# A graph network's count matrix in blocks of 256 destinations instead of 320

## The chip, the cores and the metric

One core of a Trainium2 chip runs the whole program. The metric is the device time of one execution in microseconds; lower is better.

## The reference, cut to what matters

Four layers work on the same graph of 12500 nodes and 412500 edges, sorted by destination. Three of them are sums over edges that need only how many edges lead from each source to each destination; the first and third are linear in the rows that are summed:

```python
# layer 0: gradient of a two-layer graph convolution, both hops over src -> dst
agg = jax.ops.segment_sum(h[src], dst, num_segments=N)
...
dH = jax.grad(H_total)(x)          # sums over dst -> src as well
# layer 2: mean of the neighbours
msgs = x[edge_src]
summed = jax.ops.segment_sum(msgs, edge_dst, num_segments=n)
neigh_mean = summed / jnp.maximum(cnt, 1.0)[:, None]
```

Layers 1 (a tensor product per edge) and 3 (attention) gather rows edge by edge.

## The kernel before, in words

Nodes are padded to 12800, seen as 100 slots of 128 partitions. The kernel first looks at the edges and takes the ordered path; what follows is that path.

**The count matrix.** `build_adjacency` (tiles named ba_) makes the dense matrix F of counts, source (partition and slot) by destination, in bf16, 327.7 MB in HBM. Two neighbouring destinations are a window; a window's at most 128 edges lie on the partitions. For 16 windows (a group) VectorE makes two one-hot tensors, `hp` (partition of the source) and `hm` (slot of the source and which of two destinations), in two buffers each; TensorE multiplies them, one product per window, 8 windows into one PSUM unit, two units in turn. Each unit is evicted into the block `blk`, two buffers: most by ScalarE, those listed in `MINE` by VectorE, which does it after the one-hots of the next group. A finished block of `DB` destinations is one store to `F0` or `F1`. GpSimd scatters degrees at the same time.

**Its three uses.** `adjacency_product` multiplies rows by F: SP reads a block in pieces (10 pieces, five buffers in the first use, tiles d_, called d0 here; 4 pieces and four buffers in the third, d2), TensorE does one product per slot with `DB` columns, ScalarE copies the result. In d0 a side job runs, `DegreeSums`: one-hot tensors of `JB` steps on VectorE, `JB` small products on TensorE after pieces 2, 5 and 8 of each block.

`adjacency_transposed_product` (tiles tp_) multiplies by the transpose. For each of five groups of 20 slots it goes through all destinations in chunks of 128: `turn` transposes 20 tiles of 128 x 128 into PSUM, ScalarE and VectorE copy them out to `flip`, and `add` multiplies them with `low`, the rows of that chunk, into a PSUM sum. TensorE's order is turn(c), add(c-1), with ten chunks unrolled in one round and ten rounds in a group. SP fetches tiles when `taken` tells that one is free: two tiles, each of two blocks side by side, so of five chunks.

Every phase ends in a barrier of all engines, so a phase's end is a sum of what its slowest engine did. The phases run in the order build, degree weights, d0, a row phase, transposed product, the two edge loops with d2 between them.

Everything at module level and in these functions that has BW, DB, BLOCKS or JB in it follows from the edit without a changed line: G = BW // WB groups per block, the length of pieces, the columns of a product, and the side job's groups.

Of the kernel before, what the change touches and what calls it, by code (L numbers as in the profile page):

```python
# [15 lines left out]
BF16 = mybir.dt.bfloat16  # L16
# [5 lines left out]
P = 128  # L22
D = 32
N = 12500
NB = 100
NP = P * NB
# [27 lines left out]
HEAD = 16  # L54
HROWS, HCOLS = 124, EP // HEAD // 124
WG = WINS // P
BW = 160
DB = BW * WD
BLOCKS = NP // DB
WB = 16  # L60
ZC = 3 * D
JB = 27
JS = 3 * JB
SG = 20
FP16 = mybir.dt.float16
# [2041 lines left out]
def build_adjacency(nc, m):  # L2107
# [1 line left out]

    G, UNIT, LEN = BW // WB, WB // 2, NB * WD  # L2110
    UNITS = 2 * G
    MINE = (6, 16)
    with Phase(nc, "ba") as ph:
        line = ph.sb("line", [P, LEN], BF16)
        pairs = ph.sb("pairs", [P, 2, 2, BW, 2], BF16)
# [3 lines left out]
        ps = [ph.ps(f"ps{u}", [P, UNIT, 256]) for u in range(2)]  # L2119
        names = ("lines", "dv", "hot", "made", "put")  # L2120
        lines, dv, hot, made, put = (ph.sem(k) for k in names)
        kept = [ph.sem(f"kept{u}") for u in range(2)]
# [19 lines left out]
        @block.vector  # L2142
        def _(dve):
            v = nc.vector
            n = Steps()
            link = linker(dve, dv, n)
            dve.wait_ge(lines, 1)
            with dve.Fori(0, BLOCKS // 2) as i:
                n.enter(i, 2)
                for b in range(2):  # L2150
                    at = bass.ds((i * 2 + b) * BW, BW)
                    for k, of in enumerate((m["key1"], m["key2"])):
                        last = v.tensor_copy(pairs[:, b, k, :, :], of[:, at][:, :, None].to_broadcast([P, BW, 2]))
                    link(last)
                    for g in range(G):
                        r, steps = g % 2, slice(WB * g, WB * g + WB)
                        dve.wait_ge(made, i * (2 * UNITS) + b * UNITS + 2 * g + 2)
                        one_hots(v, line, hp[:, r, :, :], pairs[:, b, 0, steps, :], P)
                        one_hots(v, line, hm[:, r, :, :], pairs[:, b, 1, steps, :], LEN).then_inc(hot, 1)
                        if 2 * (g - 1) in MINE:  # L2160
                            j = 2 * (g - 1)
                            dve.wait_ge(stored[b], i * 16 + 16)
                            dve.wait_ge(made, i * (2 * UNITS) + b * UNITS + j + 5)
                            evict(v.tensor_copy, b, j)
            n.leave(BLOCKS // 2)
# [65 lines left out]
def adjacency_product(nc, m, name, parts, width, Z, R=4, pieces=4, job=None):  # L2231


    PIECE = NB // pieces
    USES = pieces // R
    with Phase(nc, name) as ph:
        tiles = ph.sb("tiles", [P, R, PIECE, DB], BF16)
        ps = [ph.ps(f"ps{b}", [P, 512]) for b in range(2)]
        taken, kept = ph.sem("taken"), ph.sem("kept")
        landed = [ph.sem(f"landed{r}") for r in range(R)]  # L2240
        side = job(nc, m, ph) if job else None
        block = ph.ctx.enter_context(nc.Block())

        @block.sync
        def _(sp):
            with sp.Fori(0, BLOCKS // 2) as i:
                for b in range(2):
                    for r in range(pieces):
                        sp.wait_ge(taken, i * (2 * pieces) + b * pieces + r + 1)
                        sp.dma_start(tiles[:, r % R, :, :], m[f"F{b}"][bass.ds(i, 1), :, r * PIECE:(r + 1) * PIECE, :]  # L2250
                                     .rearrange("o p s d -> p (o s) d")).then_inc(landed[r % R], 16)

        @block.tensor
        def _(pe):
            pe.sem_inc(taken, R)
            if side:
                side.begin(pe)
            with pe.Fori(0, BLOCKS // 2) as i:
                for b in range(2):
                    pe.wait_ge(kept, i * 2 + b + 1)  # L2260
                    for r in range(pieces):
                        pe.wait_ge(landed[r % R], i * (32 * USES) + 16 * (b * USES + r // R + 1))
                        for k in range(PIECE):
                            s = r * PIECE + k
                            last = nc.tensor.matmul(ps[b][0:width, 0:DB], parts[:, s, 0:width], tiles[:, r % R, k, :],  # L2265
                                                    start=(s == 0), stop=(s == NB - 1))
                        last.then_inc(taken, 1)
                        if side and r in (2, 5, 8):
                            side.products(pe, i, b, (2, 5, 8).index(r))
            if side:  # L2270
                side.finish(pe)

        @block.scalar
        def _(act):
            act.sem_inc(kept, 2)
            with act.Fori(0, BLOCKS // 2) as i:
                for b in range(2):
                    act.wait_ge(taken, i * (2 * pieces) + (b + 1) * pieces + R)
                    nc.scalar.copy(Z[0:width, bass.ds((i * 2 + b) * DB, DB)], ps[b][0:width, 0:DB]).then_inc(kept, 1)
            act.wait_ge(kept, BLOCKS + 2)  # L2280

        if side:
            @block.vector
            def _(dve):
                side.one_hot_rows(dve)
# [138 lines left out]
def adjacency_transposed_product(nc, m, parts):  # L2424


    W, SB = 3 * D, 2 * DB
    CH = SB // P
    SUPER = NP // SB
    UNITS = ((0, 8), (8, 8), (16, 4))  # L2430
    FIT = 512 // W
    with Phase(nc, "tp") as ph:
        tiles = ph.sb("tiles", [P, 2, SG, SB], BF16)
        low = ph.sb("low", [P, 2, CH, W], BF16)
        flip = ph.sb("flip", [P, 2, SG * P], BF16)
        identb = ph.sb("identb", [P, P], BF16)
        zb = ph.sb("zb", [P, 4 * P], BF16)
# [3 lines left out]
        ready, given, used, taken, done, emptied, dv = (ph.sem(k) for k in names)  # L2441
        turned = [ph.sem(f"turned{u}") for u in range(3)]
        kept = [ph.sem(f"kept{u}") for u in range(3)]
        landed = [ph.sem(f"landed{b}") for b in range(2)]
        block = ph.ctx.enter_context(nc.Block())
        GROUPS, ROUND = NB // SG, SUPER // 2
        PER = 2 * CH

        def evict(eng, copy, c, u, base):
            first, size = UNITS[u]  # L2450
# [4 lines left out]
        @block.sync  # L2455
        def _(sp):
            for g in range(GROUPS):
                with sp.Fori(0, ROUND) as i:
                    for b in range(2):
                        sp.wait_ge(taken, i * 2 + (g * SUPER + b + 1))  # L2460
                        for h in range(2):
                            sp.dma_start(tiles[:, b, :, h * DB:(h + 1) * DB],
                                         m[f"F{h}"][bass.ds(i * 2 + b, 1), :, g * SG:(g + 1) * SG, :]
                                         .rearrange("o p s d -> p (o s) d")).then_inc(landed[b], 16)

        @block.vector
        def _(dve):
# [4 lines left out]
            for g in range(GROUPS):  # L2472
                with dve.Fori(0, ROUND) as i:
                    for c in range(PER):
                        if c % CH == 0:
                            b = c // CH
                            dve.wait_ge(used, i * PER + (g * ROUND * PER + c + 1))
                            v.tensor_copy(low[:, b, :, :], parts[:, bass.ds((i * 2 + b) * CH, CH), 0:W]).then_inc(given, 1)
                        evict(dve, v.tensor_copy, c, 1, i * PER + g * ROUND * PER)
                        if c % 2 == 0:  # L2480
                            evict(dve, v.tensor_copy, c, 2, i * PER + g * ROUND * PER)
                dve.wait_ge(done, g + 1)
                at = slice(g * SG, (g + 1) * SG)
                agg = m["agg"][:, at, :]
                sums = agg.rearrange("p (k t) f -> p k t f", k=SG // FIT)
                part = [acc[:, :, 0:FIT * W].rearrange("p k (t r f) -> p k t r f", t=FIT, r=3)[:, :, :, r, :] for r in range(3)]
                for k in range(SG // FIT):
                    link(v.tensor_copy(sums[:, k, :, :], part[0][:, k, :, :]))
                for r in (1, 2):
                    for k in range(SG // FIT):  # L2490
                        link(v.tensor_tensor(sums[:, k, :, :], sums[:, k, :, :], part[r][:, k, :, :], ALU.add))
                dve.sem_inc(emptied, 1)
                link(v.tensor_tensor(agg, agg, m["dinv"][:, at][:, :, None].to_broadcast([P, SG, D]), ALU.mult))
                link(v.tensor_tensor(m["X"][:, at, :], m["X"][:, at, :], agg, ALU.add))
# [10 lines left out]
        @block.tensor  # L2505
        def _(pe):
            mm = nc.tensor.matmul
            pe.sem_inc(taken, 2)
            pe.sem_inc(used, 2)
            pe.wait_ge(ready, 2)  # L2510
            for g in range(GROUPS):
# [4 lines left out]
                with pe.Fori(0, ROUND) as i:  # L2516
                    base = g * ROUND * PER

                    def turn(c):
                        b, ch = c // CH, c % CH  # L2520
                        if ch == 0:
                            pe.wait_ge(landed[b], i * 32 + (g * ROUND * 32 + 32))
                        for u, (first, size) in enumerate(UNITS):
                            if g or c:
                                pe.wait_ge(kept[u], i * PER + (base + c))
# [5 lines left out]
                    def add(c):  # L2531
                        b, ch = c // CH, c % CH
                        if ch == 0:
                            pe.wait_ge(given, i * 2 + (g * SUPER + b + 1))
                        for u in range(3):
                            pe.wait_ge(kept[u], i * PER + (base + c + 1))
                        for t in range(SG):
# [278 lines left out]
```

## Time and profile before

| | |
|---|---|
| median of 3 runs | 14196.54 us (14194.12 to 14197.45) |
| the profiled execution | 14233.85 us, span 14232.1 us |
| build, first to last store | 722.7 to 2009.5 us |
| d0, first issue to last product | 2100.6 to 2892.9 us |
| transposed product, first issue to last transpose | 3007.4 to 4174.3 us |
| d2, first issue to last product | 8806.9 to 9579.4 us |
| busy in the span | VectorE 8380.0, GpSimd 6942.6, TensorE 6025.5, ScalarE 3001.1 us |

Durations and starts come from the one profiled execution; the median is of executions without a profile. In a timeline, instructions of one engine overlap a little, so the distance of two starts, not the duration, is what an instruction costs in a row of its like. KB are 1024 bytes, MB and GB are powers of ten.

### The profile page before, as it was taken

The numbers are of one execution on the slowest core, as the hardware profiler recorded it, in microseconds if no ns is written. First come the engines' busy times: TensorE is split into PE (matmuls) and PEld (weight loads), VectorE is DVE, ScalarE is ACT, GpSimd is POOL, SyncE is SP. The second block draws the span as 40 slices with busy tenths as digits, with TensorE's granted clock in tenths as the row PEclk, the third lists the DMA queues.
The fourth block names the chain that finished last, engine by engine and source line by source line (L and its number), as shares of the span: only waits on it lengthen the run. The fifth ranks groups of instructions, "written<-read, shape, count | busy, mean of one in ns | idle before, by whom it ended". The sixth has DMA issues, their size and how long they took to land. (4 is left out here: it accounts for less than half of the span.)

```text
span 14232.1 us, 145085 instructions
## 1 busy us (share of the span) xinstructions
PE 6025.5 (42%) x50009; PEld 4324.5 (30%) x50009; DVE 8380.0 (59%) x10647; ACT 3001.1 (21%) x3296; POOL 6942.6 (49%) x7014
## 2 busy tenths in 40 slices
PE   4355549988864555555555552772000000000000
PEld 3344437778862222222222221661000000000000
DVE  8899987744447999999999992001222222222222
ACT  0178750035541111111111110001111111111110
POOL 4121000000007777777777762003777777777775
PEclk9899989989987888888888886995555555555555
DMA  5155559979971111111111112990122222222221
GB/s 225 42 248 245 248 238 417 417 208 279 286 221 37 38 38 42 40 38 38 39 43 38 38 34 111 428 389 22 50 54 54 54 51 56 51 56 51 56 51 29
DMA packets 919581, 1814.93 MB, mean 128 GB/s; under 512 B 155188, under 2 KB 744658, under 8 KB 891346
## 3 DMA queue, kind: packets, MB, share of 16 engines
q1 hardware_dynamic: 676578, 1529.12, 29.4%
q0 software_dynamic: 224928, 175.95, 7.4%
q10 hardware_dynamic: 18000, 108.97, 1.9%
q8 instruction: 34, 0.56, 0.0%
q14 instruction: 41, 0.34, 0.0%
HBM read 1300.87 MB, written 512.64 MB: 127 GB/s over the span
## 5 line engine op out<-in xcount | busy, mean ns | idle before, releaser
L865 POOL DMA_INDIRECT fp_g<-HT,fp_ix x3224 | 3210.4, 996 | 3235.5 <-DMA fp_ix<-src 2222.4
L865 POOL DMA_INDIRECT atf_g<-KV,atf_ix x3224 | 3051.1, 946 | 1002.9 <-issue 983.4
L1492 PE MATMUL fp_psW<-fp_v,fp_hid 128*128 128x512 f32 x3224 | 1815.1, 646 | 1868.4 <-DVE fp_p L1562 1864.6
L1904 PE MATMUL acf_psT<-ident,acf_pad 128*128 128x128 f32 x3 | 0.9, 439 | 4231.4 <-DVE acf_pad L1865 4231.4
L1810 DVE TENSOR_TENSOR atf_prod<-atf_qo,atf_g 128x1664 f32<-128x1664 f32 x62 | 117.3, 1892 | 2018.9 <-DMA atf_g<-KV,atf_ix 2018.7
L2265 PE MATMUL d_ps<-d_tiles,parts 128*96 128x320 bf16 x8000 | 1175.2, 301 | 304.3 <-DMA d_tiles<-F 304.3
L1492 PEld LDWEIGHTS fp_psW<-fp_v,fp_hid 128*128 128x128 f32 x3224 | 583.8, 202 | 2325.0 <-issue 1722.6
L1904 PEld LDWEIGHTS acf_psT<-ident,acf_pad 128*128 128x128 f32 x3 | 0.5, 212 | 4232.6 <-DVE acf_pad L1865 4232.6
L2128 ACT CAST ba_blk<-ba_ps 128x1600 bf16<-128x1600 f32 x720 | 1058.8, 1570 | 399.0 <-PE ba_ps L2178 399.0
L2265 PEld LDWEIGHTS d_ps<-d_tiles,parts 128*96 128x96 bf16 x8000 | 942.9, 123 | 504.6 <-DMA d_tiles<-F 402.0
L1562 DVE TENSOR_TENSOR fp_p<-fp_psW,fp_vp 128x256 f32<-128x256 f32 x2418 | 1040.8, 486 | 0.0
L2178 PE MATMUL ba_ps<-ba_hm,ba_hp 128*128 128x200 bf16 x6400 | 752.0, 270 | 576.9 <-DVE ba_hm L2009 193.8
L1545 DVE TENSOR_REDUCE fp_pq<-fp_p 128x128 f32<-128x1024 f32 x806 | 974.3, 1209 | 0.0
L1441 ACT ACTIVATE fp_hid<-fp_psH,fp_c 128x256 f32<-128x256 f32 x806 | 373.7, 473 | 2647.2 <-PE fp_psH L1479 2647.2
L2453 DVE COPY tp_flip<-tp_tr 128x1024 bf16<-128x1024 bf16 x750 | 428.6, 599 | 642.9 <-PE tp_tr L2527 642.9
L2178 PEld LDWEIGHTS ba_ps<-ba_hm,ba_hp 128*128 128x128 bf16 x6400 | 573.6, 105 | 755.2 <-DVE ba_hm L2009 361.1
L2453 ACT COPY tp_flip<-tp_tr 128x1024 bf16<-128x1024 bf16 x750 | 628.6, 872 | 559.9 <-PE tp_tr L2527 559.7
L2009 DVE TENSOR_TENSOR ba_hm<-ba_line,ba_pairs 128x3200 bf16<-128x3200 bf16 x400 | 726.6, 1816 | 0.0
L2527 PE MATMUL tp_tr<-tp_identb,tp_tiles 128*128 128x128 bf16 x10000 | 653.9, 222 | 105.9 <-DMA tp_tiles<-F 87.9
L1806 DVE TENSOR_TENSOR_SCAN atf_qo<-atf_same,atf_qm 128x848 f32<-128x848 f32 x124 | 232.2, 1918 | 753.7 <-ACT atf_qm L1773 753.7
L1494 PE MATMUL fp_psW<-fp_b2p,fp_ones 128*128 128x512 bf16 x1612 | 638.4, 396 | 0.0
L2527 PEld LDWEIGHTS tp_tr<-tp_identb,tp_tiles 128*128 128x128 bf16 x10000 | 583.5, 99 | 125.7 <-issue 82.9
(365 smaller groups left out, 10367.5 us busy)
## 6 DMA issues: line engine op xcount, KB each, us to landing
F<-ba_blk SPq DMA_DIRECT2D x40, 8000.0 KB, 20.7
d_tiles<-F SPq DMA_DIRECT2D x400, 800.0 KB, 8.1
tp_tiles<-F SPq DMA_DIRECT2D x200, 1600.0 KB, 11.0
d_tiles<-F SPq DMA_DIRECT2D x160, 2000.0 KB, 15.4
SC<-atf_rows ACTq DMA_DIRECT2D x62, 884.0 KB
EX<-hw_zero SPq DMA_DIRECT2D x64, 806.0 KB
fp_ef<-in_efT SPq DMA_DIRECT2D x62, 832.0 KB, 4.6
fp_g<-HT,fp_ix POOLq DMA_INDIRECT x3224
```

The source lines that it names most:

```text
L865: pool.indirect_dma_start(out=g[:, b, c, :], out_offset=None, in_=table, in_offset=bass.IndirectOffsetOnAxis(ap=ix[:, b, c:c + 1], axis=0) ...
L1441: nc.scalar.activation(hid[:, lb % 2, :], psH[lb % 2][:, 0:2 * P], ACT.Relu, bias=c1[:, 0:1]).then_inc(relued, 1)
L1492: nc.tensor.matmul(two, hid[:, k, h * P:(h + 1) * P], v2[:, :, :].rearrange("p r w -> p (r w)"), start=True, stop=False)
L1494: last = nc.tensor.matmul(two, ones[:, :], b2p[:, :, :].rearrange("p r w -> p (r w)"), start=False, stop=True)
L1545: v.tensor_reduce(pq[:, :, c:c + Q, :], p2[:, k, :, :, :].rearrange("p x r (o j) -> p x (r o) j", o=MUL), AX, ALU.add).then_inc(summed, 1)
L1562: last = v.tensor_tensor(p2[:, k, 1 + x, :, :].rearrange("p r (o j) -> p r o j", o=MUL), psW[k][:, :, 192:256].rearrange("p r (o j) -> p r ...
L2009: return v.tensor_tensor(to.rearrange("p k (w o) -> p k w o", o=2), line[:, None, 0:width].rearrange("p k (w o) -> p k w o", o=2).to_broad ...
L2128: return copy(blk[:, b, :, d0:d0 + UNIT * WD].rearrange("p s (w d) -> p w s d", d=WD), ps[j % 2][:, :, 0:LEN].rearrange("p w (s d) -> p w ...
L2178: last = nc.tensor.matmul(ps[u][:, w, 0:LEN], hp[:, g % 2, s, :], hm[:, g % 2, s, :], start=True, stop=True)
L2265: last = nc.tensor.matmul(ps[b][0:width, 0:DB], parts[:, s, 0:width], tiles[:, r % R, k, :], start=(s == 0), stop=(s == NB - 1))
L2453: copy(flip[:, c % 2, first * P:(first + size) * P], tr[u][:, 0:size * P]).then_inc(kept[u], 1)
L2527: last = nc.tensor.transpose(tr[u][:, t * P:(t + 1) * P], tiles[:, b, first + t, ch * P:(ch + 1) * P], identb[:, :])
```

## The change

Blocks hold 128 windows (256 destinations) instead of 160 (320), so there are 50 instead of 40, each of 8 groups; the side job's groups have 22 steps instead of 27. VectorE evicts one unit of a block's 16 instead of two of 20. `F0` holds the first 25 blocks and `F1` the last 25, instead of even and odd ones. A tile of the transposed product is one block, a single run per partition in SBUF, and five are in flight; the ten chunks of a round are five tiles of two.

```
--- before.py
+++ after.py
@@ -54,12 +54,12 @@
 HEAD = 16
 HROWS, HCOLS = 124, EP // HEAD // 124
 WG = WINS // P
-BW = 160
+BW = 128
 DB = BW * WD
 BLOCKS = NP // DB
 WB = 16
 ZC = 3 * D
-JB = 27
+JB = 22
 JS = 3 * JB
 SG = 20
 FP16 = mybir.dt.float16
@@ -2109,7 +2109,7 @@
 
     G, UNIT, LEN = BW // WB, WB // 2, NB * WD
     UNITS = 2 * G
-    MINE = (6, 16)
+    MINE = (6,)
     with Phase(nc, "ba") as ph:
         line = ph.sb("line", [P, LEN], BF16)
         pairs = ph.sb("pairs", [P, 2, 2, BW, 2], BF16)
@@ -2148,7 +2148,7 @@
             with dve.Fori(0, BLOCKS // 2) as i:
                 n.enter(i, 2)
                 for b in range(2):
-                    at = bass.ds((i * 2 + b) * BW, BW)
+                    at = bass.ds((i + b * (BLOCKS // 2)) * BW, BW)
                     for k, of in enumerate((m["key1"], m["key2"])):
                         last = v.tensor_copy(pairs[:, b, k, :, :], of[:, at][:, :, None].to_broadcast([P, BW, 2]))
                     link(last)
@@ -2276,7 +2276,7 @@
             with act.Fori(0, BLOCKS // 2) as i:
                 for b in range(2):
                     act.wait_ge(taken, i * (2 * pieces) + (b + 1) * pieces + R)
-                    nc.scalar.copy(Z[0:width, bass.ds((i * 2 + b) * DB, DB)], ps[b][0:width, 0:DB]).then_inc(kept, 1)
+                    nc.scalar.copy(Z[0:width, bass.ds((i + b * (BLOCKS // 2)) * DB, DB)], ps[b][0:width, 0:DB]).then_inc(kept, 1)
             act.wait_ge(kept, BLOCKS + 2)
 
         if side:
@@ -2424,14 +2424,13 @@
 def adjacency_transposed_product(nc, m, parts):
 
 
-    W, SB = 3 * D, 2 * DB
-    CH = SB // P
-    SUPER = NP // SB
+    W, R = 3 * D, 5
+    CH = DB // P
     UNITS = ((0, 8), (8, 8), (16, 4))
     FIT = 512 // W
     with Phase(nc, "tp") as ph:
-        tiles = ph.sb("tiles", [P, 2, SG, SB], BF16)
-        low = ph.sb("low", [P, 2, CH, W], BF16)
+        tiles = ph.sb("tiles", [P, R, SG, DB], BF16)
+        low = ph.sb("low", [P, R, CH, W], BF16)
         flip = ph.sb("flip", [P, 2, SG * P], BF16)
         identb = ph.sb("identb", [P, P], BF16)
         zb = ph.sb("zb", [P, 4 * P], BF16)
@@ -2441,10 +2440,10 @@
         ready, given, used, taken, done, emptied, dv = (ph.sem(k) for k in names)
         turned = [ph.sem(f"turned{u}") for u in range(3)]
         kept = [ph.sem(f"kept{u}") for u in range(3)]
-        landed = [ph.sem(f"landed{b}") for b in range(2)]
-        block = ph.ctx.enter_context(nc.Block())
-        GROUPS, ROUND = NB // SG, SUPER // 2
-        PER = 2 * CH
+        landed = [ph.sem(f"landed{b}") for b in range(R)]
+        block = ph.ctx.enter_context(nc.Block())
+        GROUPS, ROUND = NB // SG, BLOCKS // R
+        PER = R * CH
 
         def evict(eng, copy, c, u, base):
             first, size = UNITS[u]
@@ -2455,12 +2454,11 @@
         @block.sync
         def _(sp):
             for g in range(GROUPS):
-                with sp.Fori(0, ROUND) as i:
-                    for b in range(2):
-                        sp.wait_ge(taken, i * 2 + (g * SUPER + b + 1))
-                        for h in range(2):
-                            sp.dma_start(tiles[:, b, :, h * DB:(h + 1) * DB],
-                                         m[f"F{h}"][bass.ds(i * 2 + b, 1), :, g * SG:(g + 1) * SG, :]
+                for h in range(2):
+                    with sp.Fori(0, ROUND // 2) as i:
+                        for b in range(R):
+                            sp.wait_ge(taken, i * R + (g * BLOCKS + h * (BLOCKS // 2) + b + 1))
+                            sp.dma_start(tiles[:, b, :, :], m[f"F{h}"][bass.ds(i * R + b, 1), :, g * SG:(g + 1) * SG, :]
                                          .rearrange("o p s d -> p (o s) d")).then_inc(landed[b], 16)
 
         @block.vector
@@ -2475,7 +2473,7 @@
                         if c % CH == 0:
                             b = c // CH
                             dve.wait_ge(used, i * PER + (g * ROUND * PER + c + 1))
-                            v.tensor_copy(low[:, b, :, :], parts[:, bass.ds((i * 2 + b) * CH, CH), 0:W]).then_inc(given, 1)
+                            v.tensor_copy(low[:, b, :, :], parts[:, bass.ds((i * R + b) * CH, CH), 0:W]).then_inc(given, 1)
                         evict(dve, v.tensor_copy, c, 1, i * PER + g * ROUND * PER)
                         if c % 2 == 0:
                             evict(dve, v.tensor_copy, c, 2, i * PER + g * ROUND * PER)
@@ -2505,7 +2503,7 @@
         @block.tensor
         def _(pe):
             mm = nc.tensor.matmul
-            pe.sem_inc(taken, 2)
+            pe.sem_inc(taken, R)
             pe.sem_inc(used, 2)
             pe.wait_ge(ready, 2)
             for g in range(GROUPS):
@@ -2519,7 +2517,7 @@
                     def turn(c):
                         b, ch = c // CH, c % CH
                         if ch == 0:
-                            pe.wait_ge(landed[b], i * 32 + (g * ROUND * 32 + 32))
+                            pe.wait_ge(landed[b], i * 16 + (g * ROUND * 16 + 16))
                         for u, (first, size) in enumerate(UNITS):
                             if g or c:
                                 pe.wait_ge(kept[u], i * PER + (base + c))
@@ -2531,7 +2529,7 @@
                     def add(c):
                         b, ch = c // CH, c % CH
                         if ch == 0:
-                            pe.wait_ge(given, i * 2 + (g * SUPER + b + 1))
+                            pe.wait_ge(given, i * R + (g * BLOCKS + b + 1))
                         for u in range(3):
                             pe.wait_ge(kept[u], i * PER + (base + c + 1))
                         for t in range(SG):
```

## Rows read from the trace of the kernel before

**Rows 1.** The page: what all queues moved in each of the 40 slices of 356 us
```profile
GB/s 225 42 248 245 248 238 417 417 208 279 286 221 37 38 38 42 40 38 38 39 43 38 38 34 111 428 389 22 50 54 54 54 51 56 51 56 51 56 51 29
```

**Rows 2.** Stretches: build, d0, transposed product, d2; columns: PE, PEld, DVE, ACT, POOL busy; PEclk, DMA share, GB/s
```profile
722.60:2009.40 1286.80, 730.86 (x6232) 557.44 (x6230) 1274.31 (x931) 1032.01 (x702) 157.91 (x87) 0.91 0.59 248
2110.00:2880.00 770.00, 706.74 (x7099) 600.56 (x7098) 613.08 (x469) 16.46 (x39) 0.00 (x0) 1.00 1.02 417
3007.40:4176.50 1169.10, 1037.47 (x20037) 1006.00 (x20038) 479.23 (x908) 628.64 (x750) 0.00 (x0) 0.97 1.04 281
8825.00:9550.00 725.00, 545.41 (x3794) 454.12 (x3793) 0.00 (x0) 16.04 (x38) 0.00 (x0) 1.00 1.01 428
```

**Rows 3.** Tile ba_blk (ns min/median/max, first and last start us), and its stores on the page
```profile
L2128 ACT CAST ba_blk<-ba_ps x720: 1493/1566/1683, 689.7 to 2007.7; 128x1600 bf16<-128x1600 f32 x180
L2128 DVE CAST ba_blk<-ba_ps x80: 1811/1815/1819, 699.8 to 2002.8; 128x1600 bf16<-128x1600 f32 x80
...
L2201 SPq DMA_DIRECT2D F<-ba_blk x40: 332/332/360, 722.7 to 2009.5; - x40
...
F<-ba_blk SPq DMA_DIRECT2D x40, 8000.0 KB, 20.7
```

**Rows 4.** Timeline of VectorE in the build: start us, duration us, instruction
```profile
1210.91 1.81 DVE L2128 CAST ba_blk<-ba_ps 128x1600 bf16<-128x1600 f32 x1
1212.65 0.55 DVE L2153 COPY ba_pairs<-key 128x320 bf16 x2
1213.33 1.23 DVE L2009 TENSOR_TENSOR ba_hp<-ba_line,ba_pairs 128x2048 bf16<-128x2048 bf16 x1
...
1216.21 1.22 DVE L2009 TENSOR_TENSOR ba_hp<-ba_line,ba_pairs 128x2048 bf16<-128x2048 bf16 x1
```

**Rows 5.** Timeline of ScalarE in the build; in brackets the idle time before, and its releaser
```profile
1214.41 11.71 ACT L2128 CAST ba_blk<-ba_ps 128x1600 bf16<-128x1600 f32 x8 [2.59 <-PE ba_ps L2178]
1227.07 1.52 ACT L2128 CAST ba_blk<-ba_ps 128x1600 bf16<-128x1600 f32 x1 [0.95 <-PE ba_ps L2178]
```

**Rows 6.** Timeline of TensorE in the transposed product: a round's end and start, a group's end
```profile
3452.62 1.28 PE L2527 MATMUL tp_tr<-tp_identb,tp_tiles 128*128 128x128 bf16 x20
3453.74 1.01 PE L2538 MATMUL tp_acc<-tp_low,tp_flip 128*128 128x96 bf16 x20
3454.91 1.01 PE L2538 MATMUL tp_acc<-tp_low,tp_flip 128*128 128x96 bf16 x20 [0.16 <-ACT tp_flip L2453]
3455.76 1.28 PE L2527 MATMUL tp_tr<-tp_identb,tp_tiles 128*128 128x128 bf16 x20
3457.47 1.29 PE L2527 MATMUL tp_tr<-tp_identb,tp_tiles 128*128 128x128 bf16 x20 [0.43 <-ACT tp_flip L2453]
...
3477.92 1.03 PE L2549 MATMUL tp_acc<-tp_zb 128*128 128x512 bf16 x4
...
3489.18 1.01 PE L2538 MATMUL tp_acc<-tp_low,tp_flip 128*128 128x96 bf16 x20
```

**Rows 7.** Waits from 3000 to 4185 us: total us, times, longest
```profile
PE tp_tr L2527 <- DMA tp_tiles<-F: 87.9, 57, 12.7
```

**Rows 8.** Tiles tp_tiles, then d_tiles in d0, then in d2 (columns as in rows 3)
```profile
L2527 PE MATMUL tp_tr<-tp_identb,tp_tiles x10000: 219/219/314, 3022.2 to 4174.3; 128*128 128x128 bf16 x197
...
L2462 SPq DMA_DIRECT2D tp_tiles<-F x200: 372/2650/6528, 3007.4 to 4152.8; - x100
...
L2265 PE MATMUL d_ps<-d_tiles,parts x4000: 297/299/499, 2104.8 to 2892.9; 128*96 128x320 bf16 x191
...
L2250 SPq DMA_DIRECT2D d_tiles<-F x400: 332/333/357, 2100.6 to 2882.8; - x134
...
L2265 PE MATMUL d_ps<-d_tiles,parts x4000: 299/299/502, 8815.2 to 9579.4; 128*96 128x320 bf16 x191
...
L2250 SPq DMA_DIRECT2D d_tiles<-F x160: 332/333/1397, 8806.9 to 9560.6; - x160
```

**Rows 9.** Timeline of TensorE in d2: the 25 products of one piece
```profile
9303.46 3.60 PE L2265 MATMUL d_ps<-d_tiles,parts 128*96 128x320 bf16 x25 [1.20 <-DMA d_tiles<-F]
```

More of the change, by code:

```diff
@@ L56 @@
 WG = WINS // P
-BW = 160
+BW = 128
 DB = BW * WD
@@ L61 @@
 ZC = 3 * D
-JB = 27
+JB = 22
 JS = 3 * JB
@@ L2111, in build_adjacency @@
     UNITS = 2 * G
-    MINE = (6, 16)
+    MINE = (6,)
     with Phase(nc, "ba") as ph:
@@ L2150, in _ @@
                 for b in range(2):
-                    at = bass.ds((i * 2 + b) * BW, BW)
+                    at = bass.ds((i + b * (BLOCKS // 2)) * BW, BW)
                     for k, of in enumerate((m["key1"], m["key2"])):
@@ L2278, in _ @@
                     act.wait_ge(taken, i * (2 * pieces) + (b + 1) * pieces + R)
-                    nc.scalar.copy(Z[0:width, bass.ds((i * 2 + b) * DB, DB)], ps[b][0:width, 0:DB]).then_inc(kept, 1)
+                    nc.scalar.copy(Z[0:width, bass.ds((i + b * (BLOCKS // 2)) * DB, DB)], ps[b][0:width, 0:DB]).then_inc(kept, 1)
             act.wait_ge(kept, BLOCKS + 2)
@@ L2424, in adjacency_transposed_product @@
 def adjacency_transposed_product(nc, m, parts):
-    W, SB = 3 * D, 2 * DB
-    CH = SB // P
-    SUPER = NP // SB
+    W, R = 3 * D, 5
+    CH = DB // P
     UNITS = ((0, 8), (8, 8), (16, 4))
@@ L2432, in adjacency_transposed_product @@
     with Phase(nc, "tp") as ph:
-        tiles = ph.sb("tiles", [P, 2, SG, SB], BF16)
-        low = ph.sb("low", [P, 2, CH, W], BF16)
+        tiles = ph.sb("tiles", [P, R, SG, DB], BF16)
+        low = ph.sb("low", [P, R, CH, W], BF16)
         flip = ph.sb("flip", [P, 2, SG * P], BF16)
@@ L2443, in adjacency_transposed_product @@
         kept = [ph.sem(f"kept{u}") for u in range(3)]
-        landed = [ph.sem(f"landed{b}") for b in range(2)]
+        landed = [ph.sem(f"landed{b}") for b in range(R)]
         block = ph.ctx.enter_context(nc.Block())
-        GROUPS, ROUND = NB // SG, SUPER // 2
-        PER = 2 * CH
+        GROUPS, ROUND = NB // SG, BLOCKS // R
+        PER = R * CH
         def evict(eng, copy, c, u, base):
@@ L2457, in _ @@
             for g in range(GROUPS):
[L2458 to L2463, printed above, removed]
+                for h in range(2):
+                    with sp.Fori(0, ROUND // 2) as i:
+                        for b in range(R):
+                            sp.wait_ge(taken, i * R + (g * BLOCKS + h * (BLOCKS // 2) + b + 1))
+                            sp.dma_start(tiles[:, b, :, :], m[f"F{h}"][bass.ds(i * R + b, 1), :, g * SG:(g + 1) * SG, :]
                                          .rearrange("o p s d -> p (o s) d")).then_inc(landed[b], 16)
@@ L2477, in _ @@
                             dve.wait_ge(used, i * PER + (g * ROUND * PER + c + 1))
-                            v.tensor_copy(low[:, b, :, :], parts[:, bass.ds((i * 2 + b) * CH, CH), 0:W]).then_inc(given, 1)
+                            v.tensor_copy(low[:, b, :, :], parts[:, bass.ds((i * R + b) * CH, CH), 0:W]).then_inc(given, 1)
                         evict(dve, v.tensor_copy, c, 1, i * PER + g * ROUND * PER)
@@ L2507, in _ @@
             mm = nc.tensor.matmul
-            pe.sem_inc(taken, 2)
+            pe.sem_inc(taken, R)
             pe.sem_inc(used, 2)
@@ L2521, in turn @@
                         if ch == 0:
-                            pe.wait_ge(landed[b], i * 32 + (g * ROUND * 32 + 32))
+                            pe.wait_ge(landed[b], i * 16 + (g * ROUND * 16 + 16))
                         for u, (first, size) in enumerate(UNITS):
@@ L2533, in add @@
                         if ch == 0:
-                            pe.wait_ge(given, i * 2 + (g * SUPER + b + 1))
+                            pe.wait_ge(given, i * R + (g * BLOCKS + b + 1))
                         for u in range(3):
```

## The prediction

> **What bounds the kernel now.** I read the page first, for where transfers run hard [rows 1], then one stretch for each stage the edit touches [rows 2], then in each stage the thing that waits for nothing. Four stages make or use the count matrix, and the edit touches all of them: the build, the degree product (d0), the transposed product, and the mean layer's product (d2). The two edge loops from 4180 us to 8760 us and from 9600 us on have no changed line in them.
>
> In the build VectorE is busy 1274.31 of 1286.80 us, ScalarE 1032.01, the queues 0.59 [rows 2]: VectorE sets the pace. In both products the queues are full (share 1.01 and 1.02) at 417 and 428 GB/s while TensorE is busy 92% and 75% [rows 2]. In the transposed product the queues are just as full (1.04), but move only 281 GB/s, and TensorE's transposes waited for tiles 57 times, 87.9 us [rows 2, 7]. SP's 200 issues take 2.65 us by their median [rows 8], 530 of 1169 us, so issuing is not what is slow.
>
> **The build.** A block of 160 windows holds ten groups, two VectorE evictions and one pair of key copies. By start times [rows 4]: a group of one-hots lasts 1216.21-1213.33 = 2.88 us, an eviction 1212.65-1210.91 = 1.74, the copies 0.68. 10 x 2.88 + 2 x 1.74 + 0.68 = 32.96 us; the stores give (2009.5-722.7)/39 = 32.99 us per block [rows 3], so hardly anything is stall. A block of 128 has eight groups, one eviction, and the copies, which I leave at 0.68: 23.04 + 1.74 + 0.68 + 0.03 = 25.5 us. 50 x 25.5 - 40 x 32.99 = -45 us. It is 30 evictions fewer (80 to 50) at 1.74, and ten pairs of copies more. The last store stands alone at the end: 20.7 us for 8000 KB [rows 3], for 6400 KB by proportion 16.6, so -4. **Build: -49 us.**
>
> That holds if ScalarE keeps up. Its back-to-back eviction takes 11.71/8 = 1.464 us [rows 5], two per group 2.93 against VectorE's 2.88: it falls back 0.05 us per group, 0.4 over the eight groups from one VectorE eviction to the next instead of 0.25 over five. What hides it is the 2.59 us for which it sits idle after each VectorE eviction [rows 5], and that VectorE needs only the product of two groups back. Queued behind a late ScalarE would be TensorE's unit, the store, and VectorE's next group. If the cover were gone: 15 x the isolated duration, 1.566 [rows 3], plus the idle 2.59 + 0.95 of today [rows 5] makes 27.03 us per block, stage 50 x 27.03 = 1352, +76 us against my sum. Lower end 0, upper +76; I take 0, as the idle is six times the drift.
>
> **The transposed product.** Work is unchanged: 500 chunks of 20 transposes and 20 products, ten chunks to a round, 50 rounds. Three things change: a tile is a whole SBUF run of 20 x 256 x 2 = 10240 bytes instead of pieces of 640 (the old tile put two blocks side by side, so its rows were cut); five tiles of two chunks are in flight instead of two of five; the count copies `low` go from 100 to 250.
>
> A round without waiting for data, from [rows 6]: first to second turn 1.71 us; eight times 1.12 + 0.85 from turn to add to turn, 15.76; last turn to add 1.12; to the last add 1.17; to the next round 0.85. Together 20.6 us, 50 times 1031. At each of four group borders from the closing products at 3477.92 to the first add at 3489.18 there are 11.26 us where a round has 1.71 + 1.12 = 2.83: 4 x 8.4 = 34. The first tile lands earlier: in d0 800 KB took 2100.6 to 2104.8, 4.2 us; in d2 2000 KB 8806.9 to 8815.2, 8.3 [rows 8]; for 1280 KB between them 5.8, where the old pair of 1600 KB took 3007.4 to 3022.2, 14.8. So the last add ends at 3007.4 + 5.8 + 1031 + 34 = 4078 instead of 4176.5 [rows 2]. **-98 us.** The 87.9 us of waits name nearly the same sum from the other side: what goes is those waits and the slow transposes after them.
>
> Can the queues deliver? Fit one run's time on one of 16 queues as a fixed part plus bytes: 6400 bytes at 417 GB/s are 0.2456 us, 16000 at 428 are 0.5981, so 36.7 ps per byte and 10.5 ns a run. For 640 bytes that predicts 301 GB/s; measured 281. So the run length explains most of the low rate. For 10240 it gives 424 GB/s; a round needs 6.55 MB in 20.6 us, 318 GB/s. There is room, and a wait that vanishes makes TensorE the bound at 20.6 us, nothing else: ScalarE is busy 629 and VectorE 479 of 1169. The 150 extra `low` copies go before an eviction on VectorE, which is busy 41% of the stage; bounds 0 and, at the nearest row's 0.55/2 us [rows 4] with each in the path, 41 us; I take 0. TensorE reads six more waits a round (landed, given), all met when it comes to them; the 0.85 us from add to turn already hold three such waits and no gap [rows 6], so 0.
>
> The Trainium skill, "DMA: Bandwidth & Descriptors", Specifications, puts the least size for line rate at 512 bytes. By that rule 640-byte runs are at full rate already; the trace disagrees, with 281 GB/s at a queue share of 1.04.
>
> **The two products.** They are bound by transfers, of the same 327.7 MB each. Runs shrink, 6400 to 5120 bytes and 16000 to 12800. By the same fit, 0.1986 and 0.4806 us a run: 64000/16 runs take 794 us against 786, 25600/16 take 769 against 766. Shorter first and last pieces give back 1 us and 2. **d0 +7, d2 +1.** Bounds for both together: 0 (the rates stay) and +15 (the fixed part is 13 ns a run, as the line through 281 GB/s at 640 bytes has it). TensorE: 25 matmuls of 320 columns start over (3.60-0.30)/24 = 137.5 ns apart [rows 9]; 20 transposes of 128 columns over 1.12 us are 56 ns; in between, 256 columns are 110 ns. 5000 x 0.110 = 4000 x 0.1375: no change, hidden under the transfers. On VectorE d0's one-hots go from 120 groups of 27 steps to 150 of 22. VectorE is busy 613 of 770 us there [rows 2]; even if a group did not get shorter at all, a quarter more is 766, and still fits. Hidden; the cover is thin only at that end.
>
> The same skill, "SBUF — State Buffer", The DMA setup-cost knee, charges about 2 us to every transfer. Unhidden, d0's 100 more transfers would cost 200 us by that figure. The trace has d0's 800 KB pieces at one per 1.97 us (ten are 8.19 MB, at 417 GB/s), less than that fixed part and the bytes together, so with five in flight it is hidden.
>
> **Sum.** -49 - 98 + 7 + 1 = -139 us. The profiled execution took 14233.85 (span 14232.1), so 14095 for its like; the median of the plain runs is 14196.54, 37 lower. The part of those 37 us that sits in the transfer-bound stages can't be seen, so I shade the gain by 2 and take 14196.5 - 137 = 14060.
>
> **The rivals.**
> (a) Both gains as summed, 14030 to 14090: 0.72.
> (b) The waits for tiles are shorter without the profiler, all 37 us of the difference lying in the transposed product: 14097. For it, the stage is at the queues' limit; against it, nothing shows where the 37 us lie. 0.08.
> (c) ScalarE becomes the bound of the build, +76: 14136. The drift per group is real; the idle speaks against it. 0.07.
> (d) The low rate of the transposed product is not from the runs but from the place read (a fifth of each row), and stays 281 GB/s: 327.7 MB are 1166 us, only the first tile's 9 us are won: 14196.5 - 49 - 9 + 8 = 14147. The fit's 301 speaks against it. 0.06. The 512-byte rule of the Trainium skill ("DMA: Bandwidth & Descriptors", Specifications) would come out at this time.
> (e) Slower: the evictions of the build write pieces of two elements at a step of 512 bytes instead of 640. If that step is dearer, ScalarE binds: a block of 28.2 us eats all 137 us, which is an eviction of (28.2-3.54)/15 = 1.64 us back to back instead of 1.464, 12% more; at 20% a block takes 29.9 us and the time is 14280. No row shows such a step. 0.03.
> (f) The build's evictions on VectorE were not what it waited for, and the rates don't move: 14190, 0.02. Better than 14030 (queues and starts gain more): 0.02.
>
> **How the numbers follow.** Within 0.2% (28 us) a measurement of this kernel can't be told from no change. Faster has (a) to (d) and the better case, 0.95; same 0.02; slower 0.03. The range for 8 in 10 takes (a), (b) and their surroundings: 14028 to 14115; (c) and (d) lie outside.
>
> **What would show it.** Build: stores 25.5 us apart, VectorE's evictions 50, ScalarE's idle after one still above 1 us. Transposed product: issue to last add near 1071 us, no wait for tiles but the first of each group, rate near 306 GB/s with queue share clearly under 1. d0 and d2: 412 and 426 GB/s, spans +7 and +1. I am wrong if turns still wait for transfers, if VectorE's one-hots in the build wait for products, or if an eviction on either engine takes longer than 1.57 or 1.82 us.

## The result, and the profile after

| | before | after |
|---|---|---|
| median of 4 | 14195.33 us (14190.87 to 14197.45) | 14060.14 us (14057.39 to 14065.78) |
| profiled span | 14232.1 us | 14057.3 us |

The ratio is 0.9906, 95% interval 0.9894 to 0.9919: 135 us less, where 137 were forecast.

The stretches of [rows 2] in the changed kernel (columns as there, behind the stretch and its length):

```profile
714.30:1971.90 1257.60, 756.77 (x6264) 564.45 (x6261) 1234.16 (x926) 1076.05 (x735) 164.46 (x90) 0.90 0.60 255
2070.00:2840.00 770.00, 715.00 (x8072) 657.61 (x8071) 624.89 (x586) 17.68 (x48) 0.00 (x0) 1.00 1.02 414
2969.80:4038.90 1069.10, 1019.39 (x20038) 996.89 (x20039) 502.89 (x1058) 628.25 (x750) 0.00 (x0) 0.99 0.86 307
8660.00:9390.00 730.00, 554.20 (x4729) 505.69 (x4728) 0.00 (x0) 17.64 (x48) 0.00 (x0) 1.00 1.01 426
```

d0 and d2 move 414 and 426 GB/s instead of 417 and 428 [rows 2]. The transposed product moves 307, with a queue share of 0.86 instead of 1.04, and TensorE is busy 95% of it. Its transposes waited for tiles twice, 8.8 us, where they had waited 57 times [rows 7].

First and last starts, answering to [rows 3, 8]: the stores of the build, then tp_tiles, then d_tiles in d0 and in d2:

```profile
L2201 SPq DMA_DIRECT2D F<-ba_blk x50: 332/332/359, 714.3 to 1972.0; - x50
...
L2525 PE MATMUL tp_tr<-tp_identb,tp_tiles x10000: 218/219/315, 2975.8 to 4036.4; 128*128 128x128 bf16 x197
...
L2461 SPq DMA_DIRECT2D tp_tiles<-F x250: 332/333/442, 2969.8 to 4016.3; - x125
...
L2265 PE MATMUL d_ps<-d_tiles,parts x5000: 270/273/450, 2063.5 to 2856.4; 128*96 128x256 bf16 x193
...
L2250 SPq DMA_DIRECT2D d_tiles<-F x500: 332/333/1275, 2059.0 to 2848.3; - x167
...
L2265 PE MATMUL d_ps<-d_tiles,parts x5000: 272/273/446, 8645.8 to 9415.6; 128*96 128x256 bf16 x193
...
L2250 SPq DMA_DIRECT2D d_tiles<-F x200: 332/333/377, 8639.5 to 9400.5; - x100
```

From these and their partners in [rows 3, 8], in us:

| stage | before | after | moved | forecast |
|---|---|---|---|---|
| build, per block (stores' distance) | 32.99 | 25.67 | | 25.5 |
| build, to the last store's landing | 2030.2 | 1988.7 | -41.5 | -49 |
| d0, first issue to last product | 792.3 | 797.4 | +5.1 | +7 |
| transposed product, first issue to last transpose | 1166.9 | 1066.6 | -100.3 | -98 |
| d2, first issue to last product | 772.5 | 776.1 | +3.6 | +1 |

They sum to -133. The two profiled spans differ by 175; the rest lies where no line changed: from the last transpose to d2's first issue 4632.6 us became 4603.1, from d2's last product to the end 4652.7 became 4641.7. The twelve kernels of the experiments have 4601 to 4605 and 4639 to 4642 there. So the profiled execution of before was some 40 us slow in its edge loops, which accounts for the 37 us between it and its median.

Why the build gave 7 us less than forecast is seen on VectorE and ScalarE (VectorE's waits in the build: total us, times, longest; then timelines, in brackets idle time and releaser):

```profile
DVE ba_hp L2009 <- PE ba_ps L2178: 9.3, 26, 3.4
```

```profile
1241.09 1.23 DVE L2009 TENSOR_TENSOR ba_hp<-ba_line,ba_pairs 128x2048 bf16<-128x2048 bf16 x1
...
1244.29 1.23 DVE L2009 TENSOR_TENSOR ba_hp<-ba_line,ba_pairs 128x2048 bf16<-128x2048 bf16 x1 [0.25 <-PE ba_ps L2178]
...
1259.92 1.23 DVE L2009 TENSOR_TENSOR ba_hp<-ba_line,ba_pairs 128x2048 bf16<-128x2048 bf16 x1 [3.43 <-PE ba_ps L2178]
```
```profile
1239.75 2.97 ACT L2128 CAST ba_blk<-ba_ps 128x1600 bf16<-128x1600 f32 x2 [2.71 <-PE ba_ps L2178]
...
1255.39 4.34 ACT L2128 CAST ba_blk<-ba_ps 128x1600 bf16<-128x1600 f32 x3 [3.69 <-DMA F<-ba_blk]
```

The group at 1241.09 takes 3.20 us to the next instead of 2.88: VectorE waits for the product of two groups back, which came late after its own eviction. It does so in every second block, 25 times by 0.17 to 0.26 us, and once for 3.43 us, behind a store that landed late and held ScalarE for 3.69. The kernel before has no such wait. The prediction had named it as a sign of being wrong.

What the blocks with a wait have apart is TensorE's clock. Stretches after VectorE's eviction of 1210.95 (no wait follows), up to the next eviction, and after that one, of 1236.26 (columns as in [rows 2]); then TensorE's first 16 products after each:

```profile
1213.50:1216.70 3.20, 2.80 (x18) 2.20 (x17) 3.20 (x4) 2.66 (x2) 0.00 (x0) 0.50 0.60 256
1216.90:1237.20 20.30, 11.33 (x106) 8.21 (x104) 20.18 (x16) 19.11 (x14) 5.97 (x2) 1.00 0.61 161
1237.40:1244.00 6.60, 5.41 (x32) 4.26 (x32) 6.46 (x5) 4.03 (x3) 0.04 (x1) 0.50 0.88 248
```
```profile
1212.91 2.42 PE L2178 MATMUL ba_ps<-ba_hm,ba_hp 128*128 128x200 bf16 x16 [2.72 <-DVE ba_blk L2128]
1238.22 2.82 PE L2178 MATMUL ba_ps<-ba_hm,ba_hp 128*128 128x200 bf16 x16 [2.74 <-DVE ba_blk L2128]
```

TensorE is granted 0.50, 1.2 GHz of its 2.4, around each pause of 2.7 us that VectorE's eviction makes. In every second block this lasts twice as long, its products take 2.82 us instead of 2.42, and VectorE's wait follows. The kernel before has stretches as long (0.50 from 1048.6 to 1055.2 us) and no wait, and no experiment changed the clock by itself. So this goes with the wait; that it is the cause is not shown.

### The profile page after: what moved, and what is told of

Read it like the earlier page. It is cut to its first block and busy times, and to the rows that moved or that the text cites. A ratio compares the mean times of both kernels' runs of the same rounds, so it can differ in the third digit from the quotient of the medians.

```text
span 14057.3 us, 151275 instructions
## 1 busy us (share of the span) xinstructions
PE 6047.6 (43%) x52069; PEld 4436.8 (32%) x52069; DVE 8367.4 (60%) x10907; ACT 3042.6 (22%) x3346; POOL 6925.4 (49%) x7014
## 5 line engine op out<-in xcount | busy, mean ns | idle before, releaser
L2265 PE MATMUL d_ps<-d_tiles,parts 128*96 128x256 bf16 x10000 | 1200.4, 275 | 289.9 <-DMA d_tiles<-F 289.7
L2265 PEld LDWEIGHTS d_ps<-d_tiles,parts 128*96 128x96 bf16 x10000 | 1060.6, 123 | 397.8 <-DMA d_tiles<-F 391.7
L2128 ACT CAST ba_blk<-ba_ps 128x1600 bf16<-128x1600 f32 x750 | 1098.2, 1560 | 322.4 <-PE ba_ps L2178 316.6
L2009 DVE TENSOR_TENSOR ba_hm<-ba_line,ba_pairs 128x3200 bf16<-128x3200 bf16 x400 | 726.4, 1816 | 0.0
L1479 PEld LDWEIGHTS fp_psH<-fp_ef,fp_v 128*128 128x128 f32 x3224 | 496.5, 198 | 381.0 <-issue 265.4
```

The costliest lines, as they stand in the source:

```text
L1479: last = nc.tensor.matmul(psH[k][:, h * P:(h + 1) * P], v1[:, h, :], ef[:, b, q * P:(q + 1) * P], start=True, stop=True)
L2009: return v.tensor_tensor(to.rearrange("p k (w o) -> p k w o", o=2), line[:, None, 0:width].rearrange("p k (w o) -> p k w o", o=2).to_broad ...
L2128: return copy(blk[:, b, :, d0:d0 + UNIT * WD].rearrange("p s (w d) -> p w s d", d=WD), ps[j % 2][:, :, 0:LEN].rearrange("p w (s d) -> p w ...
```

## The experiments

Two theories of the transposed product were set against each other first. A: each piece into which a tile is cut costs its queue a fixed time. B: the ring of tiles was too coarse. Further down stand C and D for the build, and E, which joins A and B. Stage times are from the first issue of tp_tiles to the last transpose unless said otherwise. A piece, from here on, is what the prediction calls a run: the bytes that lie together in memory. Experiments 1 to 7 and 11 are one execution each; the two edge stretches above, which they leave alone, differ by at most 4 us among them.

**1. short_runs.** Pieces of 512 bytes in SBUF, everything else as after the change.

```diff
-tiles = ph.sb("tiles", [P, R, SG, DB], BF16)
+tiles = ph.sb("tiles", [P, SG, R, DB], BF16)
...
-sp.dma_start(tiles[:, b, :, :], m[f"F{h}"][...]
+sp.dma_start(tiles[:, :, b, :], m[f"F{h}"][...]
```

> The changed kernel, with the five tiles of the transposed product laid side by side per slot, so that a tile's rows in SBUF are runs of 512 bytes instead of 10240; number and order of transfers, tiles in flight and all work unchanged. Theory A (each run costs its queue a fixed 10.5 to 13 ns beside its bytes): 640000 runs on 16 queues of 29.3 to 31.8 ns each make the stage 1172 to 1272 us instead of 1067, the transposes wait for tiles again, and the queue share there is 1 or above. Theory B (the stage was slow before because only two coarse tiles were in flight): the stage stays within 10 us of 1067, no waits for tiles.

```profile
L2525 PE MATMUL tp_tr<-tp_identb,tp_tiles x10000: 219/219/314, 2971.1 to 4099.7; 128*128 128x128 bf16 x197
...
L2461 SPq DMA_DIRECT2D tp_tiles<-F x250: 773/4224/4898, 2962.8 to 4084.0; - x125
```
```profile
2962.80:4102.00 1139.20, 1041.26 (x20031) 1000.58 (x20038) 503.35 (x1058) 628.56 (x750) 0.00 (x0) 0.99 1.02 288
```

1136.9 us: 70 of the 100 us are back, with five tiles in flight, and the transposes wait for tiles 99 times, 46.3 us. B alone is out. A's band began at 1172, so its fixed cost was too high: at 288 GB/s a piece takes 16 x 512 / 288 = 28.4 ns of its queue, 18.8 by its bytes and 9.6 fixed, where at least 29.3 in all was expected. Two things limit this reading. These pieces are a fifth shorter than the old 640 bytes. And SP spends most of the stage in its issues, 4.22 us each by the median, so this run alone doesn't tell a cost in the queues from one in issuing; experiment 4 speaks for the queues.

**2 and 3. depth3 and depth2.** Whole runs, fewer tiles in flight.

```diff
-pe.sem_inc(taken, R)
+pe.sem_inc(taken, 3)      # depth2: 2
```

> The changed kernel with only three of the five tiles of the transposed product ever in flight (six chunks ahead; before the change it was ten). Theory A (run length): a refill takes 5.3 to 6.4 us and has 0.85 + 2 x 3.94 = 8.7 us until it is needed; the stage stays at 1067 us, within 10. Theory B (amount in flight): less in flight than before the change, so at least half of the 100 us come back, 1115 or more.

> The changed kernel with two tiles of the transposed product in flight (four chunks). Both theories see waits here: a refill of 5.3 us or more has 0.85 + 3.94 = 4.8 us. Theory A: 0.5 to 1.2 us a tile, 250 tiles, 1190 to 1370 us for the stage. It tells where depth begins to matter; if it stays under 1100, a landing is quicker than the 5.3 us of the changed kernel's shortest.

First and last starts of depth3, then of depth2, then where depth2 waits:

```profile
L2525 PE MATMUL tp_tr<-tp_identb,tp_tiles x10000: 218/219/315, 2971.1 to 4033.6; 128*128 128x128 bf16 x197
...
L2461 SPq DMA_DIRECT2D tp_tiles<-F x250: 332/333/347, 2964.9 to 4022.2; - x125
```
```profile
L2525 PE MATMUL tp_tr<-tp_identb,tp_tiles x10000: 218/219/315, 2974.7 to 4178.7; 128*128 128x128 bf16 x197
...
L2461 SPq DMA_DIRECT2D tp_tiles<-F x250: 332/333/348, 2968.5 to 4170.0; - x125
```
```profile
3307.68 1.29 PE L2525 MATMUL tp_tr<-tp_identb,tp_tiles 128*128 128x128 bf16 x20 [1.05 <-DMA tp_tiles<-F]
```

depth3 1068.7 us, depth2 1210.2. Three tiles, six chunks, are as good as five. With two, a tile's period is its landing less the 0.85 us it is issued ahead: the median landing 5.5 gives 4.65 us, 250 tiles 1162 and the four group borders 34, 1196; measured 1210. Here 3.1 us of the landing are bytes (1.31 MB at 424 GB/s), so some 2.4 us are not, and a ring that has one tile in reserve does not hide them.

**4. d2_runs.** d2 in pieces of 5120 bytes instead of 12800, by ten transfers a block instead of four.

```diff
-adjacency_product(nc, m, "d2", m["parts"], 3 * D, m["Z"])
+adjacency_product(nc, m, "d2", m["parts"], 3 * D, m["Z"], 5, 10)
```

> The changed kernel with d2 fetched in 10 pieces and five buffers like d0, so in runs of 5120 bytes instead of 12800; no side job there. Theory A (a fixed 10.5 ns a run): 38400 more runs on 16 queues, +25 us, 776 becomes 797 to 801. Rival (the rate depends on bytes alone, and d0's lower rate comes from its side job): d2 stays within 4 us of 776.

```profile
L2265 PE MATMUL d_ps<-d_tiles,parts x5000: 272/273/447, 8636.4 to 9427.7; 128*96 128x256 bf16 x193
...
L2250 SPq DMA_DIRECT2D d_tiles<-F x500: 332/333/470, 8632.3 to 9420.2; - x167
```

795.4 us against 776.1: +19.3, a little under the expected band, 8.0 ns for each of 2400 more pieces a queue; about 2 us of a shorter first transfer hide in it. The rate is 414 GB/s, d0's, with no side job beside it. SP's issues take 0.33 us here, so this cost isn't one of issuing. There are 300 more transfers as well; experiment 5 has 250 more than experiment 1 and takes 1.7 us longer, so they explain little of it.

**5. both_short.** Experiment 1, with the reading side cut as well: two transfers a tile, its even and its odd slots (the line that waits for both is left out here).

```diff
-sp.dma_start(tiles[:, :, b, :], m[f"F{h}"][...]
+for t in range(2):
+    sp.dma_start(tiles[:, :, b, :].rearrange("p (k t) d -> p k t d", t=2)[:, :, t, :],
+                 m[f"F{h}"][...].rearrange("o p (k t) d -> p (o k) t d", t=2)[:, :, t, :])
```

> Like the kernel of the first experiment (pieces of 512 bytes in SBUF, five tiles in flight), but a tile comes in two transfers, even and odd slots, so that the reading side in HBM is cut into pieces of 512 bytes as well, as it was cut into 640 before the change. Theory A2 (a piece costs more when both sides are cut; that is the part of the old 281 GB/s that the fit of 10.5 ns left open): 36.4 ns were measured for 640 bytes, less 128 bytes at 36.7 ps makes 31.7 ns, the stage about 1270 us. Rival (only the pieces in SBUF count, and the old remainder came from its coarse ring): 1137 us as in that experiment.

```profile
2973.00:4105.00 1132.00, 1041.35 (x19995) 999.71 (x19996) 502.60 (x1055) 627.58 (x749) 0.00 (x0) 0.99 1.20 288
```

1138.6 us (2966.2 to 4104.8) against 1136.9, 288 GB/s both times: A2 falls. And the queue share reads 1.20 at the same rate at which experiment 1 reads 1.02, so a share of 1 or more does not measure how full the queues are.

**6. coarse.** Whole runs, refilled in batches of two and three tiles.

```diff
-sp.wait_ge(taken, ... + b + 1)
+if b in (0, 2):
+    sp.wait_ge(taken, ... + (2 if b == 0 else R))
```

> The changed kernel with whole runs, but tiles are refilled in batches of two and three (SP waits for the last tile of a batch before it issues any), so in steps of four and six chunks where the old kernel had five and five. Theory A (pieces): the stage stays at 1067 us, within 10, as a batch's first tile lands 5.3 us after its issue and 7.9 us are left. Theory B (the ring's steps): 1115 or more.

1066.4 us (2965.5 to 4031.9), as after the change. With cheap pieces, coarse steps cost nothing.

**7. runs_1k.** Two slots side by side, pieces of 1024 bytes.

```diff
-tiles = ph.sb("tiles", [P, R, SG, DB], BF16)
+tiles = ph.sb("tiles", [P, SG // 2, R, 2 * DB], BF16)
```

> The changed kernel with two slots side by side in a run of 1024 bytes, five tiles in flight. Theory A: 1024 bytes and a fixed 9.5 to 13 ns are 47 to 51 ns, 320000 pieces on 16 queues 942 to 1012 us, under TensorE's 1067: no waits for tiles, stage within 10 us of 1067, queue share 0.9 or above. If waits return, the fixed part is larger than 15 ns.

1068.6 us (2965.4 to 4034.0), 307 GB/s, queue share 0.96. Pieces ten times longer than these bring nothing more here.

**8. old_halves.** After seven, one number stood open: a 640-byte piece at 281 GB/s costs 36.4 ns, and 23.5 + 9.6 are 33.1. On the old kernel, the first half of a tile is given back two chunks earlier; pieces, tiles and transfers stay.

```diff
-sp.wait_ge(taken, i * 2 + (g * SUPER + b + 1))
 for h in range(2):
+    sp.wait_ge((early, taken)[h], i * 2 + (g * SUPER + b + 1))
...
+if t == 0 and ch == 1:
+    last.then_inc(early, 1)
```

> The kernel before the change; only the first half of a tile of the transposed product (its first 320 columns) is given back after its third chunk instead of with the whole tile after the fifth, so that SP refills it about 4 us earlier. Pieces stay at 640 bytes, two tiles, same transfers. Theory E (what made the old stage 1167 us was piece cost and ring together: 320 pieces a queue at 33 ns are 10.6 us and a landing adds about 2 us that a ring of two tiles can't hide behind 0.85 + 9.85 us): with the earlier refill only the rate of 33 ns is left, 512000 pieces on 16 queues are 1056 us, just under TensorE: the stage falls to 1067 to 1090, the total to about 14100. Theory A3 (a 640-byte piece costs 36.4 ns by itself): 1165 us, no change.

```profile
L2528 PE MATMUL tp_tr<-tp_identb,tp_tiles x10000: 216/219/314, 3021.0 to 4100.6; 128*128 128x128 bf16 x197
...
L2462 SPq DMA_DIRECT2D tp_tiles<-F x200: 372/1217/5085, 3007.5 to 4080.0; - x100
```
```profile
3010.00:4070.00 1060.00, 992.60 (x19401) 966.31 (x19406) 465.03 (x879) 609.56 (x727) 0.00 (x0) 0.98 1.13 303
```

1093.1 us instead of 1166.9, at 303 GB/s with the same 640-byte pieces; the transposes wait for tiles 35 times, 22.3 us, instead of 57 and 87.9. Median 14116.6 against 14188.1 us, ratio 0.9950 (0.9933 to 0.9966). E holds, 3 us above its band; the total is 17 us above the 14100 expected.

**9 to 11. The build: mine_none, old_mine_none, mine_two.** C: VectorE's own list of work sets the pace. D: ScalarE is next.

```diff
-MINE = (6,)               # in the old kernel (6, 16)
+MINE = ()                 # mine_two: (6, 12)
```

> The changed kernel with no eviction of the build on VectorE: ScalarE takes all 16 units of a block. Theory C (VectorE's own list sets the build as long as ScalarE keeps up): a block costs 8 x 2.87 + 0.61 = 23.6 us, ScalarE's 16 x 1.464 = 23.4 just fits, the stores come 23.7 us apart instead of 25.67, about -95 us in all. Rival D (ScalarE is next to bind, at its isolated 1.557 us or more per eviction): 24.9 us a block or more, -40 us at best, and if filling a unit lies between two evictions, 26 and over, which is slower than now.

> The kernel before the change with no eviction of the build on VectorE, nothing else touched. Theory C: a block costs 10 x 2.88 + 0.68 = 29.5 us instead of 32.99, 40 blocks -140 us, total about 14056: the build's part of the gain, and more, without another block size. Rival D: ScalarE binds with 20 x 1.566 = 31.3 us a block, -67 us, or more than 33 and slower.

> The changed kernel with two evictions of the build on VectorE per block (units 6 and 12 of 16), which doubles the suspected cost. Theory C: +1.74 us a block, stores 27.3 to 27.5 us apart, +87 us. Rival D (ScalarE's load matters): less than half of that, as ScalarE is relieved.

Stores of the three, in this order, then the build's stretch in mine_none:

```profile
L2201 SPq DMA_DIRECT2D F<-ba_blk x50: 332/332/360, 712.7 to 1871.1; - x50
```
```profile
L2201 SPq DMA_DIRECT2D F<-ba_blk x40: 332/332/359, 719.3 to 1865.5; - x40
```
```profile
L2201 SPq DMA_DIRECT2D F<-ba_blk x50: 332/332/359, 715.3 to 2053.1; - x50
```
```profile
712.70:1871.10 1158.40, 674.07 (x6264) 501.41 (x6261) 1145.10 (x877) 1135.45 (x784) 371.44 (x91) 0.99 0.66 277
```

| kernel | us per block | expected by C | median us | ratio to before |
|---|---|---|---|---|
| mine_none | 23.64 | 23.7 | 13961.02 | 0.9837 (0.9821 to 0.9854) |
| old_mine_none | 29.39 | 29.5 | 14048.81 | 0.9900 (0.9884 to 0.9917) |
| mine_two | 27.30 | 27.3 to 27.5 | 14141.2 (one run) | |

C holds three times. One line in the old kernel is worth 142 us against its 14191.24, as much as the whole change. ScalarE is busy 1135 of 1158 us in mine_none, beside VectorE's 1145: both engines are full.

**12. old_halves_none.** Both small edits on the old kernel.

> The same with no eviction of the build on VectorE: both small edits on the old kernel, block size and tile form unchanged. If theory C and E hold they add up: 14191 - 142 - 95 = 13955, as good as the changed kernel without VectorE's evictions (13961). If only C holds, 14049.

13976.68 against 14188.1 us, ratio 0.9851 (0.9835 to 0.9867), -211; the parts were -142 and -72. It is 22 us above the 13955 expected; its transposed product takes 1096.0 us, 29 more than the changed kernel's. The best version run is mine_none, 13961.02 us: 99 us under the changed kernel, 230 under the old.

## Why the prediction came out as it did

**Build, -49.** The mechanism was right: it is the count of VectorE's evictions. Experiments 9 to 11 take one away and add one, and the block moves by 2.0 and 1.6 us in the changed kernel against 1.74. The size missed by 7: "hardly anything is stall" was carried over at 0.03 us a block and is some 0.2 (25.67 less 23.04 + 1.74 + 0.68). The prediction let no lateness behind VectorE reach back to it; a quarter of a microsecond did, in every second block, where TensorE ran at the low clock for longer. The gain needs no new block size: old_mine_none has the old blocks, and two evictions fewer are 3.6 us a block. What I said of ScalarE was half right. It is not the bound, but I had looked for its limit in the duration of an eviction, and when nothing of VectorE's stands between, it ran 16 of them in 23.6 us without a gap that mattered. I weighed a lighter VectorE only as far as the edit went, and so did not see that all of its evictions could go.

**Transposed product, -98.** The sum was right to 2 us (TensorE's round of 20.6 us, the group borders, the earlier first tile). But the sum could not test its cause: it adds up TensorE's own work for the case that nothing waits, and comes out the same whatever ended the waits. The step "so the run length explains most of the low rate" failed, as far as the time goes. The fit said 301 GB/s for 640-byte pieces and the trace 281; I took the gap for roughness. At 301 the stage would be 327.7/0.301 = 1089 us, 78 of the 100 us gained already. Experiment 8 reaches 1093 at 303 GB/s with those very pieces: they allow at least the fit's rate, and what was missing was the ring. A refill of the old tile is 320 pieces a queue at 33 ns, 10.6 us, and some 2 us of landing; it was issued 0.85 + 9.85 = 10.7 us before its use. I had read a queue share of 1.04 as "just as full", and experiment 5 shows what that reading is worth. SP's issues came to 355 us in all, too, and not to 530: their median stands for neither the short nor the long ones. They were still not the bound.

So neither part alone was the cause. Cheap pieces with coarse steps make no wait (6), short pieces with a fine ring make some (1, 8), and the old pair made 100 us. That whole runs alone would have done it in the old ring of two tiles is argued by 7.7 + 2.4 us being under 10.7; it wasn't tried.

The Trainium skill, "SBUF — State Buffer", The DMA setup-cost knee, has about 2 us on each transfer that do not scale with bytes. The landings of depth2 agree, 2.4 us beside the bytes. I used it against d0, where five transfers in flight hide it, and not where two tiles did not.

The Trainium skill, "DMA: Bandwidth & Descriptors", Specifications, has line rate from 512 bytes on. In experiment 1, 512-byte pieces run at 288 GB/s where the 12800-byte pieces of d2 reach 426; the measurement decides.

**d0 and d2, +7 and +1.** They became +5.1 and +3.6, within the bounds of 0 and 15 for both. The fixed part is 8.0 to 9.6 ns a piece by experiments 4 and 1, against 10.5.

**The total.** 135 against 137 is closer than the stages are: the build gave 7 us less, d2 took 3 more, the transposed product gave 2 more and d0 took 2 less, and the shading by 2 went the right way. In part that is luck.

**The 37 us of the profiled execution.** Rival (b) put them in the transposed product. They lie in the edge loops, and the plain runs show the full gain. Rivals (c) and (d) fall with the stage times, and (e) falls because evictions kept 1557 ns on ScalarE and 1816 on VectorE (1566 and 1815 before) at the new step of 512 bytes.

## What to carry to other kernels

When one engine's list of work sets a stage, first try it with everything taken off that list that another engine has time for, and only then change tile sizes: here one line did as much as the whole change. For a ring of tiles, compare one refill, bytes and pieces and about 2 us of landing, with the time from its issue to its use; a fit that overstates a measured rate by 7% is a reason to try a finer ring, whatever the busy share of the queues reads.

## What the runs showed of the hardware

A piece of a transfer costs its queue 8 to 10 ns beside its bytes (19.3 us for 2400 more a queue in experiment 4, 28.4 ns for 512 bytes in experiment 1), and cutting both sides costs no more than cutting the SBUF side alone (288 GB/s in experiments 1 and 5). The granted clock of TensorE in the build was 0.90 with one eviction a block on VectorE (TensorE waited for it 49 times, 133.4 us, 2.7 each), 0.78 with two (98 times, 210.9 us; mine_two) and 0.99 with none (mine_none). These are means of 2.4 GHz (1.00) and 1.2 GHz (0.50). A low mean alone did not set the pace: mine_two's block took 27.30 us, and VectorE's list makes 27.2.
